# Attention scores from float32r pieces with two heads side by side, maxima over two banks and then one, and an unrolled plan

**Trace summary.** How to read it: one execution, slowest core, us unless ns; L and a number is a source line. 1 busy time by engine, 2 the same in 40 slices (tenths; PEclk the granted TensorE clock), 3 DMA queues, 4 the chain that set the end, 5 groups by cost and what they waited for, 6 DMA issues and landing times.

```text
span 485.3 us, 8603 instructions
## 1 busy us (share of the span) xinstructions
PE 462.9 (95%) x2520; PEld 181.4 (37%) x2520; DVE 389.6 (80%) x638; ACT 314.5 (65%) x401; POOL 69.1 (14%) x205
## 2 busy tenths in 40 slices
PE   5896899899999999999999999999999999999797
PEld 5663444433233323332333333333323332322586
DVE  4994869889999999999998999999999999910622
ACT  3355655577777777777777777776777777799000
POOL 2632123320101010101011110101011010100000
PEclk9998989999999999999999999999999999999899
DMA  8228464530111102020202020111102020005132
GB/s 242 84 66 249 180 244 172 207 120 21 61 39 40 61 18 78 1 77 1 77 1 77 4 73 20 58 37 41 58 20 75 2 78 2 13 23 132 44 107 86
DMA packets 24578, 36.24 MB, mean 75 GB/s; under 512 B 4750, under 2 KB 10382, under 8 KB 24558
## 3 DMA queue, kind: packets, MB, share of 16 engines
q1 hardware_dynamic: 21166, 33.35, 21.1%
q10 hardware_dynamic: 3392, 2.62, 1.7%
HBM read 18.61 MB, written 14.93 MB: 69 GB/s over the span
## 4 chain that ended last, share of the span: by engine, by line
PE 80%; DMA 9%; DVE 6%; ACT 2%; issue 1%; SPq 1%; POOL 1%; ACTq 0%; DVEq 0%
PE ps L728 24%; PE ps L864 24%; PE ps L756 21%; PE ps L908 6%; PE ps L825 3%; DMA shared<-reciprocals 3%; DMA q_pieces<-shared 2%; DMA X<-in_x_dram 2%; DMA kst<-k_pieces 1%; DVE shared L510 1%; DVE mx L499 1%; DVE shared L527 1%; DVE shared L555 1%; PE ps L851 1%; ACT shared L651 1%
## 5 line engine op out<-in xcount | busy, mean ns | idle before, releaser
L499 DVE TENSOR_REDUCE mx<-ps 128x1 f32<-128x512 f32 x512 | 328.7, 687 | 43.2 <-PE ps L728 37.4
L609 ACT ACTIVATE prob<-ps 128x1024 f32<-128x1024 f32 x256 | 248.0, 1021 | 81.9 <-PE ps L756 80.6
L728 PE MATMUL ps<-kst,qst 96*128 96x512 bf16 x512 | 175.4, 383 | 8.0 <-DMA kst<-k_pieces 4.1
L756 PE MATMUL ps<-qst,kst 99*128 99x512 bf16 x512 | 151.2, 379 | 0.6 <-ACT shared L651 0.5
L864 PE MATMUL ps<-prob,vbuf 128*32 128x512 f32 x1024 | 136.4, 605 | 0.2 <-issue 0.2
L728 PEld LDWEIGHTS ps<-kst,qst 96*128 96x128 bf16 x512 | 49.4, 97 | 150.3 <-DVE mx L499 103.7
L756 PEld LDWEIGHTS ps<-qst,kst 99*128 99x128 bf16 x512 | 49.1, 98 | 55.1 <-ACT prob L609 9.3
L390 POOL TENSOR_TENSOR mpc<-nm,zeros 128x8 bf16<-128x8 f32 x32 | 6.4, 201 | 288.5 <-DVE nm L503 288.5
L864 PEld LDWEIGHTS ps<-prob,vbuf 128*32 128x32 f32 x1024 | 20.2, 108 | 53.7 <-issue 51.1
L825 PE MATMUL ps<-xT,WT 128*128 128x512 f32 x64 | 34.5, 640 | 0.0
L650 ACT ACTIVATE shared<-ps,dcoef 128x512 f32<-128x512 f32 x16 | 11.0, 688 | 23.4 <-PE ps L825 13.7
(11 more groups left out here) (65 smaller groups left out, 209.8 us busy)
## 6 DMA issues: line engine op xcount, KB each, us to landing
qst<-q_pieces SPq DMA_DIRECT2D x32, 192.0 KB
kst<-k_pieces SPq DMA_DIRECT2D x32, 192.0 KB
q_pieces<-shared SPq DMA_DIRECT2D x3, 768.0 KB, 3.6
k_pieces<-shared SPq DMA_DIRECT2D x3, 768.0 KB, 3.8
X<-in_x_dram SPq DMA_DIRECT2D x4, 512.0 KB, 9.8
shared<-ob SPq DMA_DIRECT2D x64, 32.0 KB
out_dram<-xs ACTq DMA_DIRECT2D x16, 128.0 KB, 1.8
q_pieces<-shared SPq DMA_DIRECT2D x3, 512.0 KB, 2.8
```

The source lines that it names most:

```text
L499: nc.vector.tensor_reduce(mx[:, hb, i // C, i % C:i % C + 1], ps[:, bank], AX.X, ALU.max).then_inc(max_done, 1)
L609: nc.scalar.activation(prob[:, s % 4, hd], ps[:, bank:bank + 2].rearrange("p c t -> p (c t)"), ACT.Exp, scale=SCALE).then_inc(exp_done, 1)
L728: nc.tensor.matmul(ps[:, bank], qst[0:KR, slot, hd, qt * P:(qt + 1) * P], kst[0:KR, slot, hd, kc * 512:(kc + 1) * 512], start=True, stop=T ...
L756: done = nc.tensor.matmul(ps[:, bank + c], kst[0:ROWS, slot, hd, s * P:(s + 1) * P], qst[0:ROWS, slot, hd, c * 512:(c + 1) * 512], start=T ...
```

**Old kernel.**

| what | value |
|---|---|
| time, median of 3 (lowest to highest) | 488.03 us (487.85 to 488.34) |
| profiled execution, span | 485.3 us |
| TensorE busy | 462.9 us (95%) |
| VectorE busy | 389.6 us (80%) |
| ScalarE busy | 314.5 us (65%) |
| GpSimd busy | 69.1 us (14%) |
| mean granted TensorE clock, share of full | 0.989 |
| stage 160 to 300 us: TensorE, VectorE, ScalarE busy | 140.0, 127.7, 102.0 us of 140 |
| 430 to 457 us: TensorE, VectorE, ScalarE busy | 23.4, 8.3, 19.1 us of 27 |
| 457 us to the end: TensorE, VectorE, ScalarE busy | 25.6, 8.1, 0.0 us |

**Task.**

```python
s1, s2 = styles[:, :H], styles[:, H:]
x = x * s1[:, None, :]
x = (x - mu) * rsqrt(var + 1e-5)                 # over the last axis
dc(w, s) = rsqrt(einsum('oi,bi->bo', w**2, s**2) + 1e-8)
q = heads((x @ q_weight.T) * dc(q_weight, s1)[:, None, :])
k = heads((x @ k_weight.T) * dc(k_weight, s1)[:, None, :])
v_flat = (x @ v_weight.T) * dc(v_weight, s1)[:, None, :] * s2[:, None, :]
attn = softmax(einsum('bhqd,bhkd->bhqk', q, k) * 16 ** -0.5)
out = einsum('bhqk,bhkd->bhqd', attn, heads(v_flat))  # heads joined again
return x_in + (out @ w_weight.T) * dc(w_weight, s2) + (v_flat @ u_weight.T) * dc(u_weight, s2)
```

**Modification.** Queries and keys are split into two float32 pieces, a high one with the 12 low bits cleared and the rest, and the score is the sum of three products of pieces (48 rows), multiplied as float32r. Even heads of a pair lie on rows 0 to 63 of the array and odd heads on rows 64 to 127; the two products of a pair go to neighbouring banks. The maxima rows are float32 pieces as well (51 rows). Chunks come in units, alternately two chunks in banks 0 and 1, with one reduction over both, and one chunk in bank 2. ScalarE's exponential takes both heads of a pair at one half of the queries. The loops are unrolled, and every engine's order follows a plan made on the host. The first stack is built by copies within SBUF instead of through DRAM. After each eight heads the denominators are inverted and GpSimd multiplies the outputs; the skip products of all tiles and the output tiles of the first sequence are further units of the stream, so that only the output tiles of the second sequence are left for the end. VectorE copies the turned maxima, which ScalarE did before, and the values are written with their ones by ScalarE. `X` is normalised in place and loaded again for the residual.

```diff
+F32R = mybir.dt.float32r
-Q_PIECES = (0, 0, 0, 1, 2, 1)
-K_PIECES = (2, 1, 0, 0, 0, 1)
+HI, LO = 0, 1
+Q_PIECES = (HI, HI, LO)
+K_PIECES = (LO, HI, HI)
+CHUNKS, HEAD_ROWS, MAX_ROWS = 32, 48, 3
...
+def max_stream(n_pairs, outs):
+    units, at, n, turn_due, turned = [], 0.0, 0, {}, 0
+    outs = list(outs)
+    while n < n_pairs * CHUNKS or turned < n_pairs:
+        wide = len(units) % 2 == 0
+        if turned in turn_due and at >= turn_due[turned] and not wide or n == n_pairs * CHUNKS:
+            at = max(at, turn_due[turned])
+            units.append((at, "turn", turned))
+            turned, at = turned + 1, at + 0.2
+            continue
+        if outs and at >= outs[0][0] and not wide:
+            units.append((at, "out", outs.pop(0)[1]))
+            at += 0.45
+            continue
+        count = 2 if wide and n % CHUNKS != CHUNKS - 1 else 1
+        units.append((at, "max", (n, count)))
+        n, at = n + count, at + (1.15 if count == 2 else 0.62)
+        if n % CHUNKS == 0:
+            at += 0.2
+            turn_due[n // CHUNKS - 1] = at + 2.0
+    assert not outs
+    return units, at
...
+        order = []
+        k, now = 0, 0.0
+        for n, job in enumerate(jobs):
+            for part in range(2 if PART[job[0]] > 0.8 else 1):
+                order.append((now, "job", (n, part)))
+                now += PART[job[0]] if n >= RING_FROM else 0.0
+                while n >= RING_FROM and units[k][0] <= now:
+                    order.append((now, "unit", k))
+                    k, now = k + 1, now + 0.22
+        ST_FROM, ST_UNITS, STEADY = now, PAIRS * STEPS * C, 232
+        for u in range(ST_UNITS):
+            now = ST_FROM + (all_units - ST_FROM) * (u + 1) / STEADY
+            while k < N_UNITS and units[k][0] <= now:
+                order.append((now, "unit", k))
+                k += 1
+            order.append((now, "st", u))
+            if u % C == C - 1 and u >= 2 * C - 1:
+                order.append((now, "pv", u // C - 1))
+        order.append((now, "pv", PAIRS * STEPS - 1))
...
+        def chunk(n):
+            p, r = divmod(n, CHUNKS)
+            half, kc, quarter, hd = r // 16, r // 8 % 2, r // 2 % 4, r % 2
+            return p, hd, 4 * half + quarter, kc
+        def rows(hd, n):
+            return slice(64 * hd, 64 * hd + n)
...
+            def first_stack(hd, m, c, split):
+                stack, pieces = ((qst, Q_PIECES), (kst, K_PIECES))[m]
+                col = slice(c * 512, (c + 1) * 512)
+                sp.wait_ge(lo_ready, split)
+                for i, piece in enumerate(pieces):
+                    sp.dma_start(stack[64 * hd + i:64 * hd + HEAD_ROWS:3, 0, col],
+                                 (hi, lo)[piece][hd * D:(hd + 1) * D, m, col]).then_inc(first_loaded[m][c], 16)
...
+            def normalise(g):
+                pool.wait_ge(rd_loaded, 16 * (g + 1))
+                nc.gpsimd.tensor_tensor(AT[:, g], AT[:, g], RD[:, g % 2], ALU.mult).then_inc(at_ready, 1)
...
+            def split_high(m, col):
+                nc.vector.tensor_scalar(hi[:, m, col].bitcast(I32), lo[:, m, col].bitcast(I32), 12, 12,
+                                        ALU.logical_shift_right, ALU.logical_shift_left).then_inc(hi_ready, 1)
...
+            def reduce_chunks(k, n, count):
+                p, r = divmod(n, CHUNKS)
+                bank = MAX_BANK if k % 2 == 0 else NARROW_BANK
+                dve.wait_ge(unit_filled, k + 1)
+                nc.vector.tensor_reduce(mx[:, p % 2, r:r + count], ps[:, bank:bank + count], AX.X, ALU.max).then_inc(unit_emptied, 1)
+                if r + count == CHUNKS:
+                    dve.wait_ge(unit_emptied, k + 1)
+                    if p >= 2:
+                        dve.wait_ge(negmax_split, p - 1)
+                    nc.vector.tensor_reduce(nm[:, p % 2].rearrange("p h (f q) -> p h f q", f=2),
+                                            mx[:, p % 2].rearrange("p (f k q h) -> p h f q k", f=2, k=C, h=2),
+                                            AX.X, ALU.max, negate=True).then_inc(negmax_ready, 1)
...
-            def reduce_chunk(h, i, hb):
...
-                nc.vector.tensor_reduce(mx[:, hb, i // C, i % C:i % C + 1], ps[:, bank], AX.X, ALU.max).then_inc(max_done, 1)
...
+                nc.scalar.activation(prob[:, v % 4, c].rearrange("p h t -> p (h t)"),
+                                     ps[:, bank:bank + 2].rearrange("p h t -> p (h t)"),
+                                     ACT.Exp, scale=SCALE).then_inc(exp_done, 1)
...
+            def score_chunks(k, n, count):
+                bank = MAX_BANK if k % 2 == 0 else NARROW_BANK
+                for i in range(count):
+                    p, hd, qt, kc = chunk(n + i)
+                    if p == 0 and (n + i) % 8 == 0 or (n + i) % CHUNKS == 0:
+                        stack_ready(p, qt // 4, kc)
+                    last = nc.tensor.matmul(ps[:, bank + i], qst[rows(hd, HEAD_ROWS), p % SLOTS, qt * P:(qt + 1) * P].bitcast(F32R),
+                                            kst[rows(hd, HEAD_ROWS), p % SLOTS, kc * 512:(kc + 1) * 512].bitcast(F32R),
+                                            start=True, stop=True)
+                last.then_inc(unit_filled, 1)
...
+            def unit(k):
+                if k >= 2:
+                    pe.wait_ge(unit_emptied, k - 1)
+                _, kind, of = units[k]
+                if kind == "max":
+                    score_chunks(k, *of)
+                if kind == "turn":
+                    turn_max(k, of)
+                if kind == "out":
+                    output_tile(k, *of)
...
+            def scores(u):
+                v, c = divmod(u, C)
+                p, s = divmod(v, STEPS)
+                if s == 0 and c == 0:
+                    pe.wait_ge(mrow_loaded[p % SLOTS], 32 * (p // SLOTS + 1))
+                if u < 2:
+                    for n in range(len(jobs)):
+                        if (job_bank(n) - ST_BANK) // 2 == u and n >= len(jobs) - JOB_BANKS:
+                            emptied(pe, n)
+                else:
+                    pe.wait_ge(exp_done, u - 1)
+                bank = ST_BANK + 2 * (u % 2)
+                for hd in range(2):
+                    last = nc.tensor.matmul(ps[:, bank + hd], kst[rows(hd, ROWS), p % SLOTS, s * P:(s + 1) * P].bitcast(F32R),
+                                            qst[rows(hd, ROWS), p % SLOTS, c * 512:(c + 1) * 512].bitcast(F32R),
+                                            start=True, stop=True)
+                last.then_inc(st_done, 1)
...
+            def weigh_values(v):
+                p, s = divmod(v, STEPS)
+                b = p // (HH * PG)
+                pe.wait_ge(exp_done, C * (v + 1))
+                if v == 0:
+                    emptied(pe, len(jobs) - 1)
+                if s == 0 and p:
+                    pe.wait_ge(pv_free, p)
                 for hd in range(2):
                     for c in range(C):
                         row = 32 * (2 * hd + c)
+                        last = nc.tensor.matmul(ps[row:row + VW, PV_BANK], vv[:, b * TB + s, 2 * (p % (HH * PG)) + hd],
+                                                prob[:, v % 4, c, hd], start=(s == 0), stop=(s == STEPS - 1),
+                                                tile_position=(0, row))
                 last.then_inc(pv_done, 1)
```

More of the change, by code:

```diff
@@ L134, in cond_attention @@
[L134 to L137, removed]
+        hi_ready, lo_ready = sem("hi_ready"), sem("lo_ready")
+        first_loaded = [[sem(f"first_loaded{m}{c}") for c in range(C)] for m in range(2)]
+        stored = [[sem(f"stored{g}{m}") for m in range(2)] for g in range(G)]
@@ L157, in cond_attention @@
[L157 to L177, removed]
+        rd_last, rlast_ready = sem("rd_last"), sem("rlast_ready")
+        x_again = [sem(f"x_again{b}") for b in range(B)]
+        out_stored = sem("out_stored")
+        jobs = [("wt", Q), ("wt", K), ("xt", 0), ("xt", 1), ("qk", 0, Q, 0), ("qk", 0, K, 0), ("xt", 2), ("xt", 3),
+                ("qk", 0, K, 1), ("qk", 0, Q, 1), ("wt", V)]
@@ new lines, in cond_attention @@
+        outs = [(60.0 + 8 * t, ("skip", t)) for t in range(NT)] + [(226.0 + 9 * t, ("att", t)) for t in range(TB)]
+        units, all_units = max_stream(PAIRS, outs)
+        N_UNITS = len(units)
+        unit_of = {}
+        for k, (_, what, v) in enumerate(units):
+            if what == "max":
+                unit_of.update({("max", v[0] + i): k for i in range(v[1])})
+            else:
+                unit_of[(what, v)] = k
+        order = []
[7 more added lines that the diff above has]
+                    k, now = k + 1, now + 0.22
@@ L179, in job_bank, with job_index @@
+        job_at = {j: when[("job", (n, 0))] for n, j in enumerate(jobs)}
+        st_at = [when[("st", u)] for u in range(ST_UNITS)] + [now + 2.0]
+        def job_index(*job):
+            return jobs.index(job)
         def job_bank(n):
-            return PV_BANK - (len(jobs) - 1 - n) % JOB_BANKS
```

(148 more changed lines are left out.)

724 lines of the change are left out of this document (276 added, 448 removed).

**Estimate beforehand.** VectorE and ScalarE were to set the pace, with TensorE just under: 35 us to the first chunk, 322 stream, 10 stalls, 25 trailing exponentials, 20 end, 8 slack make 420 us, between 397 and 452 in 8 cases of 10.

**Outcome.** New time over old: 1.2182, so slower.

The changed kernel takes 600.15 us, median of four runs (590.03 to 622.25), beside 487.94 us for the kernel before on the same chip. The ratio is 1.2182, 95% interval 1.2096 to 1.2268: it is 22% slower, where 420 us had been forecast.

A forecast was written before the change was run, and what follows sets the result against it.

The forecast's parts named there:

- late banks cost 10 us: Long stream of chunks: stalls from banks given back late were put at 10 us in the total.
- TensorE has room for VectorE's pace: Long stream: TensorE's step of values and scores, at most 2.3 us, was to fit VectorE's step of 2.36 us.
- 35 us to the first chunk: Head of the kernel: the time before the first chunk, with the first stack no longer going through DRAM.
- 322 us for 16 pairs: VectorE's stream: 302 us for 512 chunks, some 20 for maxima of pairs, copies of turned maxima, splits and 24 output units.
- The price of float32r: Scores: float32r was assumed to stream like bfloat16 with a pair's heads overlapping, four pairs a step at 0.30 us each.
- The rival that it named: Scores: float32r streams at float32's price, five groups of 1.07 us a step, some 765 us; any slowdown over 0.2% had chance 0.10.
- VectorE and ScalarE set the pace: Long stream: VectorE's 2.36 us and ScalarE's 2 x 1.02 us a step govern, with TensorE at most 2.3 us.
- TensorE's 2.3 us at most: Step of the long stream: 1.07 us of values plus four score pairs of 0.30 us each on TensorE.
- 302 had been put down: VectorE's reductions in the stream: 512 chunks at 0.59 us each take 302 us.
- a reduction over two banks at 1.15 us: VectorE's reductions: 512 columns stream in about 0.53 us and the rest is fixed, so two banks cost 1.15 us.
- 45 forecast: End of the kernel, after the last maxima: 25 us for exponentials that trail the maxima and 20 us at the end.

**Why the prediction was wrong.**

The forecast was 420 us, and the kernel took 593.7 us (600.15 with all four runs), 106 us more than the kernel before. Two steps of it failed: that late banks cost 10 us, with a clock that holds, and that TensorE has room for VectorE's pace. By the forecast's own sum, 35 us to the first chunk and 322 us for 16 pairs, the fourth pair's maxima would have been complete at some 115 us and the next twelve pairs would have taken 241; in the profile they were complete at 169.83 and took 378.5.

**The main cause: a copy put two exponentials later.** ScalarE's copy of a finished pair's output, which empties the bank of the values' products, stood behind the first two exponentials of the next pair before the change and behind the fourth after it. TensorE works in order, so it stopped at 15 changes of pair, 28.2 us in all and up to 2.1 us at a time, and behind most of these stops the granted clock stood at its lower level (1.2 of 2.4 GHz). With this copy alone put back in its old place the kernel took 529.7 us in place of 593.7: 64 of the 106 us by which it was slower than before. The prediction put all stalls from banks given back late at 10 us, without looking at the order of ScalarE's program, and had no term for the clock.

**How the 64 us divide.** With seven products that nothing reads put into each stop, and the copy still late, the kernel took 574.8 us. Some 19 us are therefore the clock alone, and the profiles of the stretch from the fourth to the sixteenth pair would make it 34; the other 45 us are mostly the stops themselves and the work of VectorE and ScalarE that stops with TensorE (28 us in that stretch), and for some 15 us a preparing stage in which that run's clock happened to be low. The Trainium skill, "TensorE: Matmul & The Clock Gate", section "HAM oscillation — how this bites in real kernels", tells of a kernel whose clock fell in every wait for a DMA between its groups of matmuls. The trace here agrees: at one change of pair TensorE waited 2.14 us, and the values' group behind it took 1.93 us in place of 1.07.

**The price of float32r: nearly right, and it still mattered.** The forecast took float32r to stream like bfloat16, with two heads side by side, at most 0.30 us for two products. The rival that it named, float32r at the price of float32 (1.07 us), was far off. At full clock two products on the two halves of the rows took 0.33 or 0.34 us, where eight single bfloat16 products of the kernel before took 1.84 us (204.68 to 206.52 us), so heads do overlap. The Trainium skill, the same page, section "The mechanism", says that products on different row groups run at the same time, and the trace agrees. But with bfloat16 operands in the same plan two products took 0.24 to 0.31 us, and with the copy early the kernel then took 503.0 us in place of 529.7. So 27 us more went with float32r: its weight loads are slower (183 ns on average for a chunk beside 93) and so are its products, which explains some 16 us at full clock; the other 11 us were gained before the fourth pair, where the clock differed too (0.86 from 60 to 160 us beside 0.83 with float32r). These shares depend on the order: with bfloat16 alone, and the copy still late, the kernel took 545.0 us, so that float32r is worth 49 us when it is removed first and the copy then 42. With both undone, 15 of the 106 us are left.

**"VectorE and ScalarE set the pace" failed even without the stops.** A step, which is one block of keys for a pair of heads, was forecast at 2.36 us from VectorE's sum, with TensorE's 2.3 us at most just under it. With the copy early, at full clock, a step took 2.86 us (22.87 us a pair of scores in eight steps), no better than the 2.85 of the kernel before, and it carried 3.6 chunks (a chunk is 128 by 512 scores that VectorE reduces to maxima) where that carried four. VectorE's own work was near its forecast, 313.3 us for the 512 chunks where 302 had been put down, and it was busy for 2.35 us of a step (82%). TensorE was busy for 2.6 us (91%): 1.07 for the values and some 1.3 for the scores and their fewer chunks, a little over the forecast, and 0.23 for the 24 output units, the output products that the change moves from the end into the stream, which its sum lacked. The last 0.27 us TensorE stood idle, nearly all of it waiting for VectorE to empty a bank, while VectorE waited for TensorE at other times: two engines that wait for each other in turn had been taken to run at one's own limit. With the output units left out, and the copy early, a step came down to 2.6 us and the stretch from the fourth to the sixteenth pair by 22 us, more than the 11 us by which the end is shorter than before with the copy early.

**The reductions over two banks saved VectorE a little and the kernel nothing.** The forecast put a reduction over two banks at 1.15 us by taking 0.53 us for the streaming of 512 columns. It took 1.22 us, about twice the 0.62 that one bank takes back to back, so there was hardly a fixed part to save. With single chunks in three banks, and the copy early, VectorE's reductions of chunks took 323.6 us in all beside 313.3, which is 10 us saved where the forecast's 0.03 us a chunk make 15; the kernel took 526.4 us beside 529.7, with intervals that overlap.

**What held.** The first chunk began at 37 us (35 forecast), the first pair's maxima were complete at 62.7 us beside 77.2 for the second head before, and the end from the last maxima took 52.9 us beside 60.4 (45 forecast, 25 for the trailing exponentials and 20 behind them). But by the fourth pair the lead was lost (169.8 us beside 151.75): the forecast started VectorE's stream at 35 us as if TensorE were free, while until 140 us TensorE interleaves it with the float32 products of the preparing stage, for 36 us of that at half clock.

**What stays open.** Where the last 15 us over the kernel before come from is shown in part. In the profile with the copy early and bfloat16 the fourth pair is level with the kernel before (151.55 us beside 151.75), the next twelve pairs take 25 us longer (298.4 beside 273.2), and the end is 13 us shorter. The loss is thus in the long stretch, where the output units cost 22 us with float32r; no run left them out with bfloat16. Why the clock is lower behind the stops with float32r isn't shown either, nor why it differs so much from run to run in the preparing stage.

**What to carry to other kernels.**

When a program is rewritten as one fixed order for each engine, check for every bank who gives it back and behind which instructions: an engine that works in order stops with all that stands behind the wait, and here TensorE paid for stops of 2 us a second time through the clock. Before an engine's own sum is taken as the pace, add to the others everything that moves into the stream; here TensorE, 91% busy, and VectorE, 82% busy, waited for each other, and the step ran at neither sum. And measure the fixed part of an instruction as it runs in a row before merging two into one: here a reduction over two banks took 1.22 us and one over one bank, back to back, 0.62.

**What the runs showed of the hardware that was not expected.**

The clock can stay low under full work. In the changed kernel's preparing stage TensorE went through float32 products and float32r chunks without a gap in the profile and remained at half clock for more than 30 us (length, busy time and count of PE, PEld, DVE, ACT, POOL, clock):

```profile
110.00:120.00 10.00, 10.00 (x21) 4.49 (x20) 3.91 (x5) 1.17 (x2) 0.00 (x0) 0.50 0.00 0
120.00:130.00 10.00, 10.00 (x14) 2.79 (x14) 5.13 (x6) 1.37 (x2) 0.00 (x0) 0.50 0.00 0
130.00:140.00 10.00, 10.00 (x18) 3.22 (x17) 4.43 (x7) 1.37 (x2) 3.44 (x6) 0.50 0.40 158
```

What TensorE had done before it fell was to stop three times between 100 and 104 us, for 0.22, 0.78 and 0.79 us. In the kernel before, the same stage with bfloat16 chunks between the float32 products had a clock of 1.00 from 70 to 110 us. The Trainium skill, "TensorE: Matmul & The Clock Gate", section "What's actually happening", says that activity releases the throttle; here a TensorE that was busy all the time stayed at the lower level, and the measurement decides.

Adding work made a kernel faster: seven products of 128 by 512 in each of 15 stops brought it from 593.7 to 574.8 us. And the time of a kernel whose clock falls so often spreads: 590 to 622 us in four runs of the same program, beside 487.4 to 488.3 for the kernel before.
